# Second layer of a two-layer graph network: heads in two halves, and all low parts of weight units on VectorE

## The edit

The second layer's units go by halves of heads: queries, keys and values of the first half, then of the second. Softmax is cut in three steps: the bias and maxima of three tiles (VectorE) when the half is complete, then per tile the exponentials (ScalarE, `soft_exp`) and the end (VectorE, `soft_end`) as steps of their own at later units. Context and y are made for each half. The hops' steps stand at other places. `POOL_UNITS` is empty, so VectorE makes every low part. VectorE adds the output bias (`bp`) tile by tile, which GpSimd did, and clears the context tile earlier. GpSimd adds the first graph product to the sum after the first hop's dot products, no longer right behind it. Row loads, buffers and the place of the gate's load follow. In the first layer the softmax of `mq` uses the same steps. The diff, cut:

```diff
+    steps.extend([("soft_exp", "mq", 0, 0), ("ahead",), ("soft_exp", "mq", 0, 1), ("soft_end", "mq", 0, 0),
+                  ("soft_exp", "mq", 0, 2), ("soft_end", "mq", 0, 1), ("soft_end", "mq", 0, 2)])
...
-    hops = {a: (k, n) for n, at in enumerate(((1, 2, 3, 6), (7, 9, 10, 13), (14, 15, 16, 18)))
-            for k, a in zip(("hop_dot", "hop_row", "hop_msg", "hop_sum"), at)}
+    def exps(name, c, *tiles):
+        return [("soft_exp", name, c, t) for t in tiles]
+
+    def ends(name, c, *tiles):
+        return [("soft_end", name, c, t) for t in tiles]
+
+    after = {1: [("hop_dot", 0)], 3: [("hop_row", 0)], 4: [("hop_msg", 0), *exps("q", 0, 0)],
+             5: [*exps("q", 0, 1), *ends("q", 0, 0)], 6: [("hop_sum", 0), *exps("q", 0, 2), *ends("q", 0, 1)],
+             7: [*ends("q", 0, 2), ("hop_dot", 1)], 8: [*exps("k", 0, 0)],
+             9: [("hop_row", 1), *exps("k", 0, 1), *ends("k", 0, 0)],
+             10: [("queries", 0), ("hop_msg", 1), *exps("k", 0, 2), *ends("k", 0, 1)],
+             11: [("queries", 1), *ends("k", 0, 2), ("hop_sum", 1)], 13: [("hop_dot", 2)], 14: [("context", 0)],
+             15: [("hop_row", 2)], 16: [("hop_msg", 2), *exps("q", 1, 0), ("y", 0, 0)],
+             17: [*exps("q", 1, 1), *ends("q", 1, 0), ("y", 0, 2)],
+             18: [*exps("q", 1, 2), *ends("q", 1, 1), ("hop_sum", 2)], 19: [("transpose_y", 0), *ends("q", 1, 2)],
+             20: [*exps("k", 1, 0), ("transpose_y", 1), ("hop_dot", 3)], 21: [("queries", 2), *exps("k", 1, 1), *ends("k", 1, 0)],
+             22: [("hop_row", 3), *exps("k", 1, 2), *ends("k", 1, 1)], 23: [("queries", 3), *ends("k", 1, 2), ("hop_msg", 3)]}
     n = 0
-    for name in ("k", "v", "q"):
-        for i in range(8):
-            unit(name, i)
-            n += 1
-            if n in hops:
-                steps.append(hops[n])
-            if name == "q":
-                steps.extend({1: [("context",)], 2: [("hop_dot", 3)], 5: [("hop_row", 3)],
-                              6: [("queries", 0), ("queries", 1), ("hop_msg", 3)], 7: [("y", 0)]}.get(i, []))
-    steps.extend([("transpose_y", 0), ("transpose_y", 1), ("softmax", "q", 1)])
-
-    run("wp", 0, 2)
-    steps.extend([("queries", 2), ("queries", 3)])
+    for c in range(2):
+        for name in ("q", "k", "v"):
+            for i in range(4 * c, 4 * c + 4):
+                unit(name, i)
+                n += 1
+                steps.extend(after.get(n, []))
+
+    run("wp", 0, 1)
     run("wp", 4, 5)
-    steps.extend([("y", 1), ("hop_sum", 3), ("transpose_y", 2)])
+    steps.append(("context", 1))
+    run("wp", 1, 2)
+    steps.append(("y", 1, 0))
     run("wp", 5, 6)
-    steps.append(("transpose_y", 3))
+    steps.extend([("y", 1, 2), ("hop_sum", 3), ("transpose_y", 2), ("transpose_y", 3)])
     run("wp", 2, 4)
+    run("wp", 6, 7)
     steps.append(("gate_weights",))
...
-    run("wp", 6, 8)
+    run("wp", 7, 8)
...
-POOL_UNITS = {UNIT_OF[(name, i)] for name in ("k", "v", "q") for i in range(1, 8, 2)}
+POOL_UNITS = set()
...
-        kf = at("kf", [P, NT, D], F32, R1)
-        k2n = at("k2n", [P, 2, NT, D], F32R, R3)
-        v_hi = at("v_hi", [P, NT, KD, P + 2], F32R, R2)
-        v_lo = at("v_lo", [P, NT, KD, P], F32R, R2 + 12.1875)
+        k2n = at("k2n", [P, 2, NT, HALF], F32R, R3)
+        kf = at("kf", [P, NT, HALF], F32, R3 + 6)
         qf = at("qf", [P, NT, D], F32, R2)
+        v_hi = at("v_hi", [P, NT, KH, P + 2], F32R, R2 + 12)
+        v_lo = at("v_lo", [P, NT, KH, P], F32R, R2 + 18.125)
+        vf = at("vf", [P, NT, HALF], F32, R2 + 18.125)
...
-                    if (name, i) == ("wp", 3):
-
-                        sp.wait_ge(base3_ready, NT)
+                    if (name, i) == ("wp", 2):
+                        load_row("bp", lambda: wait_emptied(sp, "k.1.2"))
+                    if (name, i) == ("e1", 3):
+
+                        sp.wait_ge(base3_ready, 2 * NT)
...
-                if s[0] == "unit" and s[2:] == ("g1", 3):
-
-                    for t in range(NT):
-                        wait_emptied(pool, f"g1.0.{t}")
+                if s == ("hop_row", 0):
+
+                    pool.wait_ge(aij_ready, 1)
+                    for t in range(NT):
                         pool.tensor_tensor(x_sb[:, t, 0:HID], x_sb[:, t, 0:HID], g[:, t], ALU.add).then_inc(base4_ready, 1)
-                if s == ("transpose_y", 0):
-
-                    wait_row(pool, "bp")
-                    pool.wait_ge(base4_ready, NT)
-                    for t in range(NT):
-                        pool.tensor_tensor(x_sb[:, t], x_sb[:, t], row("bp"), ALU.add).then_inc(p_chain, 1)
-                        pn[0] += 1
...
-            def softmax(name, c):
-
-                for t in range(NT):
-                    dst = {"mq": mqn, "k": kf, "q": qf}[name]
-                    dst = dst[:, t] if name == "mq" else dst[:, t, c * HALF:(c + 1) * HALF]
-                    src = out_of(f"{name}.{c}.{t}")[:] if name == "mq" else dst
-                    n = sub_no(name, c, t)
-                    act.wait_ge(q_max, n)
-                    if n > 2:
-                        act.wait_ge(q_ready, n - 2)
-                    for j in range(HALF // DH):
-                        hs = slice(j * DH, (j + 1) * DH)
-                        act.activation(dst[:, hs], src[:, hs], ACT.Exp, bias=h8[:, n % 2, j:j + 1],
-                                       accum_out=k8[:, n % 2, j:j + 1]).then_inc(q_exp, 1)
-                    if t == 0:
-                        split_up_to(split[0])
+            def soft_exp(name, c, t):
+
+                n, nh = sub_no(name, c, t), HALF // DH
+                dst = soft_tile(name, c, t)
+                src = out_of(f"{name}.{c}.{t}")[:] if name == "mq" else dst
+                act.wait_ge(q_max, n)
+                if n > NT:
+                    act.wait_ge(q_ready, n - NT)
+                for j in range(nh):
+                    hs = slice(j * DH, (j + 1) * DH)
+                    act.activation(dst[:, hs], src[:, hs], ACT.Exp, bias=h8[:, t, j:j + 1],
+                                   accum_out=k8[:, t, j:j + 1]).then_inc(q_exp, 1)
...
-                        if name in ("mq", "k") or (name, c) == ("q", 0):
-                            softmax(name, c)
-                        if name == "k":
-                            for t in range(NT):
-                                act.wait_ge(q_ready, sub_no(name, c, t))
-                                hi_part(k2n[:, 0, t, c * HALF:(c + 1) * HALF], kf[:, t, c * HALF:(c + 1) * HALF])
...
+                if kind == "ahead":
+                    split_up_to(split[0])
+                if kind == "soft_exp":
+                    soft_exp(*s[1:])
+                if kind == "soft_end" and s[1] == "k":
+                    _, name, c, t = s
+                    act.wait_ge(q_ready, sub_no(name, c, t))
+                    hi_part(k2n[:, 0, t], kf[:, t])
...
+                dve.tensor_reduce(h8[:, t], heads(src), X, ALU.max, negate=True).then_inc(q_max, 1)
...
-            def softmax(name, c):
-                for t in range(NT + 1):
-                    if t < NT:
-                        softmax_heads(name, c, t)
-                    if t:
-                        softmax_heads_end(name, c, t - 1, 0.125 if name == "mq" else None)
-                    if t == 1:
-                        split_up_to(split[0])
...
+                    if (name, i) == ("g1", 1):
+
+                        wait_emptied(dve, f"ffn_o.{NT - 1}.1")
+                        dve.memset(f(ctx1[:]), 0.0).then_inc(ctx_f, 1)
+                        dve.tensor_copy(v_hi[:, :, :, P:P + 2].rearrange("p t j c -> p (t j) c"),
+                                        ones[:, 0:2 * NT * KH].rearrange("p (j c) -> p j c", c=2)).then_inc(v_ones, 1)
+                    if (name, i) in BP_UNITS:
+
+                        t = BP_UNITS.index((name, i))
+                        wait_row(dve, "bp")
+                        dve.wait_ge(base4_ready, t + 1)
+                        dve.tensor_tensor(x_sb[:, t], x_sb[:, t], row("bp"), ALU.add).then_inc(base3_ready, 1)
...
+                        if name in ("mq", "k", "q"):
+                            for t in range(NT):
+                                soft_max(name, c, t)
...
+                if kind == "soft_end":
+                    soft_end(*s[1:])
+                    if s[1] == "k":
+                        t = s[3]
+                        dve.wait_ge(q_ready, sub_no(*s[1:]))
+                        lo_part(k2n[:, 1, t], kf[:, t], k2n[:, 0, t]).then_inc(node_split, 1)
...
-                    dve.memset(f(ctx1[:]), 0.0).then_inc(ctx_f, 1)
                     dve.wait_ge(ctx_f, 1)
-                    for b in range(3):
-                        np_ = min(3, KD - 3 * b)
-                        src = out_of(f"context.{b}")[:, 0:130 * np_].rearrange("p (j c) -> p j c", c=130)
+                    for b in range(2):
+                        pr = f"context.{s[1]}.{b}"
```

(150 more changed lines are left out.)

33 lines of the change are left out of this document (12 added, 21 removed).

## The computation

```python
def _L1_gnn_ref(x, W1, b1, Wg, bg, row, col):
    x1 = x @ W1 + b1                                   # 384 x 512
    gnn = x1
    for k in range(4):                                 # the hops
        alpha = jnp.tanh(gnn[col] @ Wi[k] + gnn[row] @ Wj[k] + bg[k])
        gnn = gnn + segment_sum(norm[:, None] * alpha * gnn[row], col)
    return jnp.concatenate([x1, gnn], axis=1)

def _L1_mix_ref(x, Wq, bq, Wk, bk, Wv, bv, Wp, bp):    # 16 heads of 64
    q, k, v = (split_heads(x @ W + b) for W, b in ((Wq, bq), (Wk, bk), (Wv, bv)))
    q, k = softmax(q, axis=-1), softmax(k, axis=-1)
    D_inv = 1.0 / (q * k.sum(axis=-2, keepdims=True)).sum(axis=-1, keepdims=True)
    context = einsum('bhtd,bhte->bhde', k, v)
    y = einsum('bhtd,bhde->bhte', q, context) * D_inv + q
    return merge_heads(y) @ Wp + bp

x = x + _L0_ffn(layernorm(x))                          # end of the first layer
xn = layernorm(x)
x = x + _L1_gnn_ref(xn, ...) + _L1_mix_ref(xn, ...)
x = x + _L1_ffn(layernorm(x))                          # top 2 of 8 experts
```

## Where the time went without the edit

| | before |
|---|---|
| time, median of 3 | 906.99 us (906.7 to 911.69) |
| span of the profiled execution | 905.8 us |
| PE busy | 823.0 us (91%) |
| PEld (weight load) busy | 713.3 us (79%) |
| DVE (VectorE) busy | 612.5 us (68%) |
| ACT (ScalarE) busy | 369.5 us (41%) |
| POOL (GpSimd) busy | 144.8 us (16%) |
| the chain that ended last | PE 52%, DVE 21%, issue 12%, ACT 8%, DMA 3%, POOL 2% |

### Profiler output for the unedited kernel

The page is one execution under the profiler, slowest core; times in us unless marked ns, Lnnn a source line. Parts: engine busy times, 40 slices in busy tenths (PEclk is TensorE's granted clock), DMA queues, the critical chain, the costliest instruction groups (busy, mean ns, idle before and its releaser), DMA issues.

```text
span 905.8 us, 11559 instructions
## 1 busy us (share of the span) xinstructions
PE 823.0 (91%) x4315; PEld 713.3 (79%) x4315; DVE 612.5 (68%) x1189; ACT 369.5 (41%) x788; POOL 144.8 (16%) x102
## 2 busy tenths in 40 slices
PE   5999999999998999979945899979988898999998
PEld 4788787899998999968732578867877677999886
DVE  8877749755547888886797764776767565666331
ACT  4121222463435667636431236553273222455220
POOL 3000039100001000040030143232141125000000
PEclk9999999999999999999986799989897999999999
DMA  5421222533333223270622023142220052224340
GB/s 189 164 71 47 71 71 77 178 110 101 117 127 118 88 77 93 98 244 8 234 81 93 24 112 121 65 169 98 89 93 24 0 168 66 76 95 156 125 150 35
DMA packets 25607, 93.25 MB, mean 103 GB/s; under 512 B 3384, under 2 KB 3512, under 8 KB 25296
## 3 DMA queue, kind: packets, MB, share of 16 engines
q1 hardware_dynamic: 24784, 89.38, 28.9%
q0 software_dynamic: 768, 3.15, 1.3%
HBM read 87.79 MB, written 1.57 MB: 99 GB/s over the span
## 4 chain that ended last, share of the span: by engine, by line
PE 52%; DVE 21%; issue 12%; ACT 8%; DMA 3%; POOL 2%; SPq 1%; DVEq 0%; ACTq 0%; POOLq 0%
PE bank L1714 23%; PE bank L1762 15%; DVE w_lo L1041 4%; DMA raw<-weights 3%; PE bank L1614 3%; PE bank L1663 3%; PE bank L1664 3%; DVE gjunk L1500 2%; ACT w_hi L793 2%; ACT kf L826 2%; ACT qf L826 2%; DVE prob L1420 1%; PE bank L1622 1%; PE bank L1804 1%; PE bank L1629 1%
## 5 line engine op out<-in xcount | busy, mean ns | idle before, releaser
L1041 DVE TENSOR_TENSOR w_lo<-raw,w_hi 128x1024 fp32r<-128x1024 f32 x128 | 180.3, 1416 | 82.7 <-ACT w_hi L793 82.3
L793 ACT ACTIVATE w_hi<-raw 128x1024 fp32r<-128x1024 f32 x140 | 147.4, 1057 | 152.5 <-PE bank L1762 85.0
L1714 PE MATMUL bank<-xn1T,w_hi 128*128 128x384 f32 x448 | 116.1, 340 | 0.0
L1762 PE MATMUL bank<-w_hi,xn3T 128*128 128x512 f32 x336 | 110.9, 408 | 4.6 <-DVE w_lo L1041 4.6
L1762 PEld LDWEIGHTS bank<-w_hi,xn3T 128*128 128x128 f32 x336 | 66.7, 198 | 19.4 <-DVE w_lo L1041 5.0
L1714 PEld LDWEIGHTS bank<-xn1T,w_hi 128*128 128x128 f32 x448 | 80.8, 189 | 0.8
L1714 PE MATMUL bank<-xn1T,w_lo 128*128 128x384 f32 x224 | 75.1, 335 | 0.0
L1714 PE MATMUL bank<-xn4T,w_hi 128*128 128x384 f32 x256 | 66.3, 340 | 2.2 <-DVE xn4T L1030 2.2
L1762 PE MATMUL bank<-w_lo,xn3T 128*128 128x512 f32 x168 | 68.0, 405 | 0.0
L1663 PE MATMUL bank<-onehot 128*128 128x384 bf16 x144 | 46.8, 326 | 2.5 <-DVE onehot L1213 2.5
L1714 PEld LDWEIGHTS bank<-xn4T,w_hi 128*128 128x128 f32 x256 | 47.1, 192 | 2.4 <-issue 2.4
(11 more groups left out here) (333 smaller groups left out, 1795.1 us busy)
## 6 DMA issues: line engine op xcount, KB each, us to landing
raw<-weights SPq DMA_DIRECT2D x140, 512.0 KB, 3.3
row_sb<-rows SPq DMA_DIRECT2D x12, 512.0 KB, 5.1
kcat<-kcat POOLq DMA_DIRECT2D x16, 192.0 KB, 3.0
w2r<-w_in SPq DMA_DIRECT2D x1, 2048.0 KB, 9.0
w1r<-w_in SPq DMA_DIRECT2D x1, 2048.0 KB, 8.5
x_sb<-x_in SPq DMA_DIRECT2D x3, 512.0 KB, 4.9
base<-x_in SPq DMA_DIRECT2D x1, 1536.0 KB, 6.4
out<-x_sb SPq DMA_DIRECT2D x6, 256.0 KB, 3.2
```

The source lines that it names most:

```text
L793: act.activation(w_hi[:, u % RING], raw[:, u % RAW], ACT.Copy).then_inc(hi_split, 1)
L1041: dve.tensor_tensor(w_lo[:, u % RING], raw[:, u % RAW], f(w_hi[:, u % RING]), ALU.subtract).then_inc(unit_split, 1)
L1714: last = pe.matmul(out_of(pr)[:, 0:N], w[pa][:, slot, k * P:(k + 1) * P], TT[src][:, pb, k], start=(k == 0 and m == 0), stop=(k == KD - 1 ...
L1762: last = pe.matmul(out_of(pr)[:], tile[:, pa, k, ts], w[pb][:, at_, j * HALF:(j + 1) * HALF], start=(kk == 0 and j == 0 and m == 0 and nam ...
```

## A guess before measuring

The prediction took TensorE, not kept fed in the second layer, as the bound. Of some 22 us lacking and a little more between, perhaps 20 return after VectorE's added work: 907 - 20 = 887 us, between 873 and 902.

## Timing with the edit

New time over old: 0.9735, so faster.

The changed kernel takes 884.64 us (883.18 to 885.55, four executions), beside 907.73 us for the kernel before (four executions too, 906.7 to 911.69). The ratio is 0.9735, with a 95% interval of 0.9712 to 0.9759: 23 us less.

The account below looks back on a forecast made before the run.

Parts of the forecast that it names:

- GpSimd's low parts: Second layer: rival explanation in the experiments, that removing GpSimd's copies, which held up VectorE and came late, brings the time.
- Where the kernel was bound: Second layer, about 528 to 754 us: TensorE bounds the kernel but is not kept fed.
- The chain named as cause: Second layer: VectorE, ScalarE and TensorE chains run with no product to cover them, so TensorE lacks work.
- the softmax of the last queries: Clearest uncovered chain: takes up the queries' bias at 694.17 us, still in the exponentials at 700.13 us.
- The 16 instructions that the prediction calls exponentials: In the last queries' softmax: 16 exponentials said to take 2.63 us.
- VectorE's bill: Second layer: 12 more low parts cost 14.6 us, up to 9.7 us comes back, about 5 us net; it fits.
- The sum: Of some 22 us lacking in three stretches, and a little more between, perhaps 20 come back: 907 to 887 us.
- three stretches of 20 us: Second layer: TensorE busy 15.43, 16.87 and 15.73 us, at granted clocks of 0.83, 0.74 and 0.91.
- The 22 us: TensorE's lack in three stretches: 12.0 us not busy plus 10.4 us by the clock, partly the same time.
- The way to the slower side: Second layer: late low parts on in-order VectorE, 1 us wait at each of 24 units, clock falling; about 920 us.

## Review

### Why the prediction was right, and where its sum was not

The main cause: the order by halves of heads and a softmax spread over units work only together. Both gave 0.9714 and 0.9735 of the time in two sets of runs. The halves with each softmax in one go gave 0.9948 (903.93 us), the spread softmax in the old order 0.9955 (904.01 us, with the steps of the hops, the graph part, at their new places), and the old order with nothing but GpSimd's low parts moved to VectorE 0.9957 (905.85 us): each of the two alone is worth nothing beyond that. The reason is in TensorE's waits. In the second layer's units it idled 25.6 us before, 30.1 us with the halves alone, 25.6 us with the spread alone and 14.5 us with both. Halves alone put more work of other kinds next to a softmax that occupies VectorE and ScalarE in one go, and that work waits behind it: 9.0 us for the copies of y's transposes, 7.7 us at a hop's message, 7.5 us at y. The spread alone finds too little work to put between. At the second hop's message TensorE waited 6.8 us, where the changed kernel has transposes of queries to do before an equally late message and waits 3.7 us in three pieces. And the queries come last, with their transposes at once behind the softmax's last piece, a wait of 5.0 us; 3.5 us of hold-ups beside GpSimd lie on the way to it.

**Where the kernel was bound: right.** All of the gain lies in the second layer's units, 242.3 us before and 218.7 us after. TensorE idled 25.6 us there before and 14.5 us after, and its matmuls took 12.5 us less by the clock, 0.93 of full speed before and 0.99 after.

**The chain named as cause: half right.** The prediction saw the softmax of the last queries, behind the last unit with nothing to cover it, as the clearest loss. In the trace of the kernel before, TensorE waits for it once, 3.2 us of the 25.6 us of idle time; its wait for a low part is longer (us in total, times, longest):

```profile
PE bank L1762 <- DVE w_lo L1041: 4.6, 1, 4.6
PE bank L1622 <- DVE qf L1102: 3.2, 1, 3.2
```

The 16 instructions that the prediction calls exponentials are eight exponentials and eight reads of their sums, one tile. Taking this softmax away from its place is not the gain by itself: with the halves and a softmax in one go it stands there no longer, and 903.93 us remain, since longer waits appear elsewhere. The prediction named the new order and the spread side by side; it did not see that neither brings anything without the other.

**VectorE's bill: it fitted, but by other terms.** Forecast were 14.6 us more for 12 low parts, up to 9.7 us back from VectorE's own low parts, and 5 us net. In the changed kernel VectorE's work in the stretch rose by 0.4 us (163.42 to 163.87 us). Its low parts cost 9.7 us more (39.0 to 48.7 us), so 4.9 us came back there. With the order left alone, VectorE's work rose by 5.1 us, but the low parts cost 13.5 us more (39.0 to 52.5 us) and only 1.1 us came back: GpSimd's messages and adds still held them up, 2.83 us for one beside a message against 1.22 us undisturbed. What the prediction left out are the dot products of the hops, which gave 6.6 us in both cases (957 to 688 ns, 24 of them).

**The sum: the answer came out by two errors against each other, so its closeness is luck in part.** The term that was mis-sized is what the stretch lacked. The prediction counted 22 us in three stretches of 20 us "and a little more between them", and let 20 of it come back. The 22 us add idle time and clock in full, though the two overlap, as the prediction itself says: TensorE was busy for 14.8 us at the lower clock level there, and half of that, 7.4 us, with 12.0 us of idle time makes 19.4 us. The whole stretch lacked 25.6 us of idle time and half of 29.8 us, 14.9 us, by the clock: 40.5 us, and 23.6 us of that came back, a little under six tenths. Three stretches picked as the worst held half of the loss, and what lay between was as much again.

**GpSimd's low parts: not the cause.** With GpSimd making half of them again in the new order, the kernel took 886.59 us, 0.9742 of the time before, and moving them alone in the old order gave 0.9957 (0.992 to 0.9995).

**The way to the slower side did not happen.** It was to be a wait of 1 us for a late low part at each of 24 units. None of TensorE's matmuls waited for a low part in that stretch, and one weight load did, for 2.9 us, in the same gap as the longest wait of the matmuls, 2.5 us for the values:

```profile
PE bank L1791 <- DVE vf L1350: 2.5, 1, 2.5
PE bank L1651 <- ACT msg L998: 2.1, 1, 2.1
```

What stays open: five steps of the hops moved too, and with the old places the new order lost 0.4 to 0.6% by the medians (887.74 us), while the spread softmax in the old order took 1.001 with them and 0.9955 with the new ones; how they act is not shown. "Halves" stands here for all that came with that order, the context and y by halves, the order of the output units and the output bias added by VectorE; none of these was varied alone. Halves with a softmax in one go were run at one set of places only, so other places for the steps that waited behind it are untested. What contention with GpSimd costs alone was not isolated either.

### What to carry to other kernels

When engines walk one list of steps in order, test a cut of a long stage and an order that offers independent work to put between its pieces together before either is judged: here each alone took about 904 us, which the old order reached without either (905.85 us, once VectorE made all low parts), and the two together took 884 us. To size what a bound engine can win back, add its idle time and the time that its work loses by the clock over the whole stage, not over the worst slices, and count no time twice; here a little under six tenths of that came back. Idle gaps cost twice where the clock falls with them: here the clock gave back more (12.5 us) than the gaps themselves (11.1 us).

### What the runs showed of the hardware

In these runs a VectorE instruction with both inputs in SBUF waited for a GpSimd instruction that was reading SBUF. In the kernel before, a dot product that takes 0.69 us otherwise took 2.88 us beside a low part on GpSimd:

```profile
571.83 2.88 DVE L1500 CUSTOM_DVE_ANT_0 gjunk<-g,row_sb 128x512 f32<-128x512 f32 x1
574.64 0.08 DVE L1500 DVE_READ_ACCUMULATOR2_ANT aij<- 128x1 f32 x1
574.64 0.68 DVE L1500 CUSTOM_DVE_ANT_0 gjunk<-g,row_sb 128x512 f32<-128x512 f32 x1
```

```profile
571.19 2.96 POOL L697 TENSOR_TENSOR w_lo<-raw,w_hi 128x1024 fp32r<-128x1024 f32 x1 [10.25 <-ACT w_hi L793]
```

GpSimd ends at 571.19 + 2.96 = 574.15 us, and the dot product 0.56 us later, near its own 0.69 us. Over all 24 dot products the mean was 957 ns there, 688 ns with GpSimd's low parts moved to VectorE in the same order, and 1047 ns with half of the low parts on GpSimd in the new order. The adds of a bank and an SBUF tile (`g` from a bank) stayed at 683 to 686 ns in both kernels. The Trainium skill, "SBUF — State Buffer", section "Who interferes with whom", says that a VectorE instruction with two SBUF inputs contends with a GpSimd instruction that reads SBUF, and calls the port pair they share an exclusive lock; both rows agree, as far as VectorE's side goes.
